# Deformable convolution, attention and expert block: lower hats shared with GpSimd, products cut at the image's edge, one expert choice for both token groups

### What does this kernel compute?

```python
# x: (8, 16, 16, 32); conv: 8 groups of 4 channels, 9 points each
def block(x):
    x = x + deform_conv(group_norm(x))        # below
    t = tokens(x)                              # 8 images x 256 tokens x 32
    n = layer_norm(t)
    t = t + softmax(n @ n.T) @ n               # attention per image
    n = layer_norm(t)
    p, i = top_k(softmax(n @ router_w + router_b), 2)     # of 8 experts
    p = p / sum(p)
    return t + sum_k p[k] * (n @ expert_w[i[k]] + expert_b[i[k]])

def deform_conv(x):
    img = pad(x @ w_in + b_in, 1)
    f = gelu(layer_norm(depthwise3x3(x) + dw_b) * ln_g + ln_b)
    offset, mask = f @ w_off + b_off, softmax(f @ w_msk + b_msk)   # over 9 points
    # bilinear samples of img at grid point + offset; zero outside
    return sum_points(mask * sample(img, offset)) @ w_out + b_out
```

### What was edited?

GpSimd forms the lower hats of chunks 0 and 1 as absolute offset minus upper hat; ScalarE keeps chunks 2 and 3. VectorE makes the first weight row ahead of the last chunk's middle hats. Products skip the rows that lie outside the image, and the two first tap buffers get zeros there once. The image's transposes move ahead of the coefficients. Scores are issued image by image, with each group's transposes. The values carry an added 1, so that the channel sum of the weighted values gives the softmax's denominator; the row sums go. The router and the experts take the centred tokens, and the deviation is multiplied in after them. The choice is made once for all 16 token tiles; expert sums are split between GpSimd and VectorE, and TensorE adds the first group's. Semaphore declarations and part of the removed lines are cut here.

```diff
-VECTOR_PAIRS = ((0, 0), (0, 1), (1, 0), (0, 2), (1, 1), (1, 2))
+VECTOR_PAIRS = ((0, 0), (1, 0), (0, 1), (0, 2), (1, 1), (1, 2))
 POOL_PAIRS = ((2, 0), (2, 1), (2, 2))
-PAIRS_OF_ROW = (((0, 0),), ((0, 1), (1, 0)), ((0, 2), (2, 0), (1, 1)), ((2, 1), (1, 2)), ((2, 2),))
+PAIRS_OF_ROW = (((0, 0),), ((1, 0), (0, 1)), ((0, 2), (2, 0), (1, 1)), ((2, 1), (1, 2)), ((2, 2),))
...
-WARM = {"start": 5, "group sums": 5, "squares": 4, "normalised": 1, "hats": 26, "layer norm": 0,
-        "projection weights": 1, "token norm": 12, "lnT": 2, "second norm": 3,
-        "second norm, last group": 6, "ln2T": 2}
+WARM = {"start": 5, "group sums": 5, "squares": 4, "normalised": 1, "hats": 22, "layer norm": 5,
+        "projection weights": 1, "token norm": 11}
...
+        ACT_LOWER = (2, 3)
         COEF = (0, 2)
         MY = (4, 5)
         SAMPLED, SPARE = 6, 7
         CONV_OUT = PV = 3
         SCORE = (3, 4, 5, 6, 7, 0, 2, 1)
-        EXPERT = (7, 0, 5, 6)
+        EXPERT = (7, 5, 6, 1, 0, 2, 5, 6)
+        GATE_T = 7
+        POOL_SUMS = ((0, 0, 2), (1, 0, 2), (1, 2, 3))
+        VECTOR_SUMS = ((0, 2, 4), (1, 3, 4))
+        def pixels_of(ty):
+            lo, hi = max(0, K - 1 - ty), min(H, H + K - 1 - ty)
+            return lo, hi
...
-            g.memset(images[96:128, 3:5, :, :, :], 0.0).then_inc(edges_ready, 1)
+            then(g.memset(images[96:128, 3:5, :, :, :], 0.0))
+            for ty in range(K - 1):
+                ins = g.memset(taps[:, ty, :, :, 0:NI * pixels_of(ty)[0]], 0.0)
+            ins.then_inc(edges_ready, 1)
...
+                if ch not in ACT_LOWER:
+                    g.wait_ge(upper_ready, ch + 1)
+                    g.tensor_tensor(hat[:, :, 0, j], absoff[:, :, j], hat[:, :, 2, j], ALU.subtract).then_inc(pool_lower_ready, 1)
             g.wait_ge(probs_ready, NCH)
-            g.wait_ge(lower_ready, NCH)
+            g.wait_ge(lower_ready, len(ACT_LOWER))
+            g.wait_ge(pool_lower_ready, NCH - len(ACT_LOWER))
...
-            rows_for_vector(1, 2, 3, 4)
+            rows_for_vector(1)
+            g.wait_ge(last_hats, 1)
+            g.wait_ge(middle_ready, NCH - 1)
+            rows_for_vector(2, 3, 4)
...
+                t = slice(ga * GT, (ga + 1) * GT)
+                g.wait_ge(tok_normed, ga + 1)
+                g.tensor_scalar(tok_q[:, t, :], tok_ln[:, t, :], 1.0, None, ALU.add).then_inc(values_ready, 1)
+                g.tensor_scalar(tok[:, t, :], tok[:, t, :], -1.0, None, ALU.add).then_inc(values_ready, 1)
+            for ga in range(GA):
+                t = slice(ga * GT, (ga + 1) * GT)
                 g.wait_ge(att_ready, ga + 1)
-                t = slice(ga * GT, (ga + 1) * GT)
+                g.wait_ge(values_ready, 2 * ga + 2)
                 g.tensor_tensor(tok2[:, t, :], att[:, t, :], tok[:, t, :], ALU.add).then_inc(tok2_ready, 1)
...
+            g.wait_ge(rtotal_ready, 1)
+            g.wait_ge(chosen, 1)
+            g.tensor_tensor(gate[:, :, :], second[:, :, :], bcast(top[:, 4, :], 2, NE), ALU.mult).then_inc(gate_ready, 1)
+            for ga, q0, q1 in POOL_SUMS:
+                g.wait_ge(gated_ready, ga * GI + q1)
+                x = gated[:, ga, q0:q1, :, :, :].rearrange("p q h e c -> p (q h) (e c)")
                 for n in (NE * C // 2, NE * C // 4):
                     then(g.tensor_tensor(x[:, :, 0:n], x[:, :, 0:n], x[:, :, n:2 * n], ALU.add))
-                g.tensor_tensor(moe[:, ga, q:q + 2, :, :].rearrange("p q h c -> p (q h) c"), x[:, :, 0:C], x[:, :, C:2 * C],
+                g.tensor_tensor(moe[:, ga, q0:q1, :, :].rearrange("p q h c -> p (q h) c"), x[:, :, 0:C], x[:, :, C:2 * C],
                                 ALU.add).then_inc(pair_summed, 1)
...
-                            ins = pe.matmul(pbank(SAMPLED, NJ, c * NJ), taps[:, ty % SLOTS, tx, c, :], ident,
+                            last = NI * pixels_of(ty)[1]
+                            ins = pe.matmul(ps[0:last, SAMPLED, c * NJ:(c + 1) * NJ], taps[:, ty % SLOTS, tx, c, 0:last], ident,
...
-            pe.wait_ge(lower_ready, 1)
-            keep_warm(SPARE, WARM["hats"])
+            pe.wait_ge(abs_ready, 1)
+            for c in range(GC):
+                ins = pe.transpose(pbank(SPARE, P, c * P), image[:, c, :], ident)
+            ins.then_inc(image_T, 1)
+            keep_warm(SAMPLED, WARM["hats"])
             add_weights(0)
             add_weights(1)
             add_taps(0)
             add_weights(2)
             pe.wait_ge(over_ready, 1)
+            pe.wait_ge(x_proj_ready, 1)
...
+                pe.wait_ge(lnT_ready, ga + 1)
+                for q in range(GI):
+                    for h in range(HALVES):
+                        ins = pe.matmul(pbank(SCORE[ga * GI + q], 2 * P, h * 2 * P), lnT[q * C:(q + 1) * C, ga, h, :],
+                                        lnT[q * C:(q + 1) * C, ga, :, :], start=True, stop=True)
+                    ins.then_inc(scores_done, 1)
+            def weighted(ga):
+                pe.wait_ge(exp_done, (ga + 1) * GI)
+                pe.wait_ge(values_ready, 2 * ga + 1)
                 for h in range(HALVES):
                     for q in range(GI):
...
+                        ins = pe.matmul(ps[q * C:(q + 1) * C, PV + ga, 0:HALVES * P], tok_q[:, ga * GT + h * GI + q, :],
                                         probs[:, ga * GI + q, h, :], start=(h == 0), stop=(h == HALVES - 1))
...
             def router(ga):
                 pe.wait_ge(ln2T_ready, ga + 1)
                 for h in range(HALVES):
-                    ins = pe.matmul(pbank(1, GI * NE, h * GI * NE), ln2T[:, ga, h, :], router_bd[:, :, :],
-                                    start=False, stop=True, skip_group_check=True)
+                    ins = pe.matmul(pbank(PV + ga, GI * NE, h * GI * NE), ln2T[:, ga, h, :], router_bd[:, :, :],
+                                    start=True, stop=True)
                 ins.then_inc(logits_done, 1)
             def residual(ga):
-                g = slice(ga * GT, (ga + 1) * GT)
-                total = pbank(PV + ga, GT * C)
                 pe.wait_ge(tok2_ready, ga + 1)
...
+                pe.wait_ge(logits_kept, ga + 1)
+                pe.matmul(pbank(PV + ga, GT * C), ident, tok2[:, ga * GT:(ga + 1) * GT, :], start=True, stop=False,
+                          skip_group_check=True)
+            def turn_gates():
+                pe.wait_ge(gate_ready, 1)
+                pe.wait_ge(gated_ready, 1)
+                for ga in range(GA):
+                    ins = pe.transpose(ps[0:GT * NE, GATE_T, ga * P:(ga + 1) * P], gate[:, ga * GT:(ga + 1) * GT, :], ident)
+                ins.then_inc(gateT_done, 1)
+            def chosen_bias(ga):
+                pe.wait_ge(gateT_ready, 1)
+                return pe.matmul(pbank(PV + ga, GT * C), gateT[:, ga, :], expert_b_bd[:, :, :], start=False, stop=(ga == 1),
+                                 skip_group_check=True)
+            def total(ga, q0, q1):
+                return pbank(PV + ga, GT * C).rearrange("p (h q c) -> p h q c", h=HALVES, q=GI)[:, :, q0:q1, :]
+            def experts(n):
+                ga, q = n // GI, n % GI
+                if n >= 6:
+                    pe.wait_ge(gated_ready, n - 4)
+                for h in range(HALVES):
+                    ins = pe.matmul(pbank(EXPERT[n], NE * C, h * NE * C), ln2T[q * C:(q + 1) * C, ga, h, :],
+                                    expert4[q * C:(q + 1) * C, :, :], start=True, stop=True)
+                ins.then_inc(experts_done, 1)
             for ga in range(GA):
                 pe.wait_ge(tok_normed, ga + 1)
                 channels_first(2 - ga, tok_ln, ga).then_inc(lnT_done, 1)
-            keep_warm(7, WARM["lnT"])
-            for ga in range(GA):
-                pe.wait_ge(lnT_ready, ga + 1)
                 scores(ga)
...
+            weighted(0)
+            att_to_tokens(0)
+            weighted(1)
+            pe.wait_ge(tok2_centred, 1)
+            channels_first(2, tok_c, 0).then_inc(ln2T_done, 1)
+            att_to_tokens(1)
             pe.wait_ge(late_ready, 4)
-            router_bias()
-            pe.wait_ge(tok2_normed, 1)
-            channels_first(2, tok2_ln, 0).then_inc(ln2T_done, 1)
             router(0)
...
+            pe.wait_ge(tok2_centred, 2)
+            channels_first(2, tok_c, 1).then_inc(ln2T_done, 1)
             router(1)
-            experts(1)
+            for n in range(6):
+                experts(n)
             residual(0)
             residual(1)
+            turn_gates()
+            experts(6)
+            experts(7)
+            chosen_bias(1).then_inc(bias_done, 1)
+            chosen_bias(0)
+            pe.wait_ge(pair_summed, 1)
+            pe.wait_ge(vector_summed, 1)
+            pe.matmul(total(0, 0, GI), ident, moe[:, 0].rearrange("p q h c -> p h q c"), start=False, stop=True,
+                      skip_group_check=True).then_inc(residual_done, 1)
...
+                if ch == NCH - 1:
+                    lower_hats(ch)
                 magnitudes(ch)
```

(162 more changed lines are left out.)

120 lines of the change are left out of this document (14 added, 106 removed).

### Where does the old version spend its time?

One profiled execution on the slowest core, in us unless ns is written; L12 is line 12 of the kernel. 1 busy time (PEld: TensorE's weight loads), 2 busy tenths in 40 slices (PEclk: granted clock), 3 DMA queues, 4 the chain that ended last, 5 costly groups with the idle time before them and its releaser, 6 DMA issues.

```text
span 94.4 us, 1576 instructions
## 1 busy us (share of the span) xinstructions
PE 74.9 (79%) x597; PEld 63.4 (67%) x597; DVE 66.4 (70%) x127; ACT 31.1 (33%) x66; POOL 44.4 (47%) x73
## 2 busy tenths in 40 slices
PE   2999993999999997979999949794468857958900
PEld 2996992899999886969999839672125646822400
DVE  2056105237968899999899356856996789999970
ACT  0552016946891564200004021509923501011000
POOL 6038999942224999999950000000030302990720
PEclk9999999858999999999999999999999999555555
DMA  0412420287000000000000000000000000000032
GB/s 4 113 39 55 92 33 14 59 247 198 0 0 0 3 7 0 3 0 0 0 7 3 0 0 0 0 0 7 0 0 0 0 0 0 0 0 0 3 56 56
DMA packets 5115, 2.36 MB, mean 25 GB/s; under 512 B 4290, under 2 KB 4643, under 8 KB 5107
## 3 DMA queue, kind: packets, MB, share of 16 engines
q1 hardware_dynamic: 4675, 2.06, 9.4%
q10 hardware_dynamic: 432, 0.20, 0.7%
HBM read 0.81 MB, written 0.26 MB: 11 GB/s over the span
## 4 chain that ended last, share of the span: by engine, by line
DVE 43%; PE 36%; ACT 11%; issue 5%; POOL 2%; DVEq 0%; POOLq 0%
PE ps L593 10%; PE ps L493 6%; DVE image_all L944 6%; DVE att_d L1092 5%; PE ps L564 5%; DVE image_all L1140 5%; DVE prod L288 4%; PE ps L531 4%; PE ps L581 3%; ACT absoff L781 2%; DVE prod L1175 2%; ACT hat L785 2%; DVE l_rest L1119 2%; ACT L764 1%; PE ps L648 1%
## 5 line engine op out<-in xcount | busy, mean ns | idle before, releaser
L493 PE MATMUL ps<-wide_ident 128*128 128x128 f32 x134 | 18.5, 291 | 1.8 <-POOL wide_ident L368 1.8
L493 PEld LDWEIGHTS ps<-wide_ident 128*128 128x128 f32 x134 | 16.9, 202 | 3.0 <-POOL wide_ident L368 1.8
L944 DVE TENSOR_TENSOR image_all<-ps,images 128x1024 f32<-128x1024 f32 (+3 forms) x8 | 14.2, 1807 | 0.4 <-PE ps L581 0.4
L477 POOL TENSOR_TENSOR prod<-prod,tok 128x256 f32<-128x256 f32 x2 | 1.9, 966 | 23.5 <-DVE prod L1099 23.5
L593 PE MATMUL ps<-wide_ident,image_all 128*128 128x128 f32 x100 | 11.9, 274 | 1.2 <-DVE image_all L944 1.2
L593 PEld LDWEIGHTS ps<-wide_ident,image_all 128*128 128x128 f32 x100 | 10.9, 141 | 1.7 <-DVE image_all L944 1.7
L484 POOL TENSOR_TENSOR image_all<-image_all 128x512 f32<-128x512 f32 (+1 forms) x6 | 6.0, 996 | 8.9 <-DVE image_all L1140 8.6
L581 PE MATMUL ps<-wide_ident,prod 128*128 128x128 f32 x81 | 9.8, 274 | 0.2 <-DVE prod L288 0.2
L581 PEld LDWEIGHTS ps<-wide_ident,prod 128*128 128x128 f32 x81 | 8.9, 141 | 0.7 <-DVE prod L288 0.7
L284 POOL TENSOR_TENSOR my<-prob,hat 128x384 f32<-128x384 f32 x8 | 7.9, 1010 | 2.3 <-DVE ps L284 2.3
L288 DVE TENSOR_TENSOR prod<-ps,hat 128x1152 f32<-128x1152 f32 x6 | 7.9, 1351 | 0.4 <-ACT ps L802 0.3
(11 more groups left out here) (171 smaller groups left out, 130.2 us busy)
## 6 DMA issues: line engine op xcount, KB each, us to landing
images<-images SPq DMA_DIRECT2D x2, 300.0 KB, 4.2
images<-images SPq DMA_DIRECT2D x2, 280.0 KB, 3.6
x_tok<-in_x SPq DMA_DIRECT2D x4, 64.0 KB, 2.4
out_dram<-prod SPq DMA_DIRECT2D x3, 64.0 KB, 2.2
x_rows<-in_x SPq DMA_DIRECT2D x1, 128.0 KB, 2.8
x_rows<-in_x ACTq DMA_DIRECT2D x1, 128.0 KB, 3.2
expert<-in_expert_w SPq DMA_DIRECT2D x4, 32.0 KB
out_dram<-prod ACTq DMA_DIRECT2D x1, 64.0 KB, 2.5
```

The costliest lines, as they stand in the source:

```text
L493: pe.matmul(pbank(bank, P), ident, ident, start=True, stop=True)
L944: v.tensor_tensor(taps[:, ty % SLOTS, t0:t1, :, :], bcast(coef_rows(ty, t0, t1).rearrange("p (t j) -> p t j", j=P), 2, GC), images[:, t0:t ...
```

### How long did it take before?

| what | value |
|---|---|
| time, median of 3 runs (lowest to highest) | 97.44 us (96.24 to 99.28) |
| profiled execution: its time, its span | 96.1 us, 94.4 us |
| PE busy | 74.9 us (79%) |
| DVE (VectorE) busy | 66.4 us (70%) |
| ACT (ScalarE) busy | 31.1 us (33%) |
| POOL (GpSimd) busy | 44.4 us (47%) |
| chain that ended last, by engine | DVE 43%, PE 36%, ACT 11%, issue 5%, POOL 2% |
| products (L944) on DVE | 14.2 us in 8 |
| PE warm-up matmuls (L493) | 18.5 us in 134 |
| row sums (L1092) on DVE | 5.1 us in 8 |
| gated experts (L1140) on DVE | 5.0 us in 8 |

### Did it help?

Run time went down by 6.6%.

The changed kernel takes 90.34 us (median of 4 runs, 90.25 to 90.95), the kernel before beside it 98.25 us (median of 4, 96.24 to 99.28). The ratio, 0.934 with an interval of 0.922 to 0.946, leaves out the two slow runs of the kernel before (99.05 and 99.28 us), and the means that it compares, 96.84 and 90.47 us, lie 6.4 us apart. The profiled executions are 94.4 and 88.5 us long, 5.9 us apart.

The account below looks back on a forecast made before the run. The prediction took the limiting engine to change from stage to stage and summed by stage: 0.6 + 0.4 + 0.5 + 0.4 + 1.7 + 1.0 + 0.8 = 5.4 us off 97.4, so 92.0 us, between 90.0 and 95.0.

Parts of the forecast that it names:

- the choice, the serial expert sums and the lost warm-ups together: Expert part: two choices become one over twice the tokens; less longer operations, serial sums and lost warm-ups, net 0.8 us.
- Warm-ups hold the projection's clock: Projection: added warm-up matmuls ahead of the layer norm's transposes may keep the clock up; at most 1.1 us, counted 0.6.
- Fewer hats on ScalarE and an earlier first row: Hat stage: dropping two of ScalarE's lower hats, with the first weight row made before the last hats, brings about 0.4 us.
- Fewer rows in the first products: Products: rows cut from the first two save 0.5 us of VectorE ahead of TensorE, so TensorE starts earlier.
- image transposes out of that stretch: Products: the image transposes leaving this stretch were 0.44 us of the chain; counted 0.4 us.
- Exponentials earlier by scores per group and image by image: Attention: scores per group and image by image let the exponentials begin about 1.7 us earlier.
- Row sums off the chain: Attention: row sums, 2.48 us on the chain at one place, give way to a 256-element sum per group; counted 1.0 us.
- GpSimd's sums slowing VectorE: Choice of experts: the slowed VectorE operation beside GpSimd's sums, 1.19 us for 64 elements, disappears; within the net 0.8 us.
- The strongest way to a slower kernel: From the scores on: half clock adds about 4 us, merged choice delays gated products 2 us, 98 us; slower has chance 0.03.

Follow-up runs that it names:

- The part of the change behind the convolution alone: Kernel before with only the new token norm and score order, added 1, centred tokens, one choice and split expert sums; 92.23 us.
- The convolution's part alone: Kernel before with only shared lower hats, early first weight row, added warm-ups, cut products and moved image transposes; 95.19 us, ratio 0.969.

### Why the total came out and several of its terms did not

The forecast was 92.0 us with a range of 90.0 to 95.0; 90.34 us lies inside, near its lower end. The forecast gains add up to 5.4 us; the two profiled spans lie 5.9 us apart, the times that the ratio compares 6.4. That the total came so near is in part luck, as the terms missed in both directions.

**Main cause: the choice of two experts is made once for both token groups.** With the choice split by group again and the rest of the change kept, the kernel took 93.71 us instead of 90.34, and from the start of the choice to the last result 16.1 us instead of 13.05 (before: 16.8). A merged choice takes 4.8 us, two separate ones 3.8 and 4.2 in that kernel, since an operation over 128 elements takes 0.29 us where one over 64 takes 0.22. So merging is worth 3.1 to 3.4 of some 6 us. The Trainium skill, in "VectorE: DVE Perf Modes", section "The TRN2 errata — SBUF-src ops pay a fixed extra latency per instruction", says that operations that read SBUF pay a fixed cost per instruction, a single large tile once and many small tiles each time; the trace agrees, as twice the elements cost 0.07 us more. The forecast counted the choice, the serial expert sums and the lost warm-ups together as a net 0.8 us; from the first exponential to the last result the change gained 3.35. This was the term most under-sized. Merging has a price that the forecast did not count: the choice waits for the second group's logits and begins 10.86 us after the first exponential, before 10.44. In the kernel with the split choice the first choice waited in the same way. So a split choice that starts with the first group's logits, 1.65 us sooner, was not measured, and beside it merging may be worth less.

**Both halves of the kernel carry the gain, the convolution's half not in every execution.** The part of the change behind the convolution alone took 92.23 us, 3.5 us under the quickest of seven executions of the kernel before beside it. The convolution's part alone took 93.37 and 94.62 us in two executions, 3.0 us under the kernel before (ratio 0.969), but 95.75 and 96.02 in two others. By the traces the gains are 3.2 us and, up to the token norm, 3.0. In the execution of 96.02 us the second was partly lost in the old attention stage: when the granted clock fell to 0.50 there, its token norm came 2.96 us earlier and its choice only 1.36. Five warm-up matmuls alone, put into the kernel before ahead of the projection, put the samples 1.63 us ahead in the profile and moved the time by nothing (ratio 1.000). There the old warm-ups and the router's bias, 1.28 and 0.61 us at half clock, stood ahead of the transposes that the choice waited for. At a clock of 1.00 they took 0.83 and 0.43 us in the kernel before and were not on its chain. The new order has neither: behind the weighted values its chain has no matmul. Its stretch from choice to last result takes 13.05 us with the clock at 0.50 during the choice, and 13.04 with it at 1.00 from 71 to 76 us of a choice that ended at 76.7 (in the kernel with all lower hats on ScalarE). This was not in the forecast. What ends last in the changed kernel is now GpSimd's expert sums, on the chain from 77.21 to 83.6 us.

**Warm-ups hold the projection's clock, at most 1.1 us and counted as 0.6: the size was too small and the cause is not shown.** Between the two profiles the faster projection is worth 1.62 us (the end of the last upper hat, 9.53 against 7.91 us after the first projection matmul), because VectorE needs 1.52 us a chunk, not 1.7, and both slow chunks counted. The forecast's own figures, 4.9 us for two chunks that VectorE could make at 1.7 us each, leave 1.5 us and not 1.1. That the warm-ups do it is not settled. The clock stayed at 1.00 in all six profiles with them; but in two of four without them it stayed as well, without them the changed kernel took 90.61 us, and alone in the kernel before they changed its time by nothing. The runs fit a fall that comes only when an execution begins its projection early: of the four that began it before 18 us, the two with the warm-ups kept the clock and the two without lost it. That is a correlation in few profiles, and why the clock fell stays open. In "TensorE: Matmul & The Clock Gate", section "Part 1: The HAM clock gate (the "warmup" mystery)", the Trainium skill says that the number of matmuls at the low clock varies between executions of one kernel; no run here shows that for one kernel, as each has one profile, but of two kernels with the same code ahead of the projection one had a clock of 0.50 to 0.87 in it from 18.0 to 21.5 us (the kernel before) and the other 1.00.

**Fewer hats on ScalarE and an earlier first row, 0.4 us: wrong.** With all lower hats back on ScalarE the first weight product came after 9.74 us against 9.81. Only the order of the first row is left, 0.16 us (from the last upper hat to that product 1.90 us, before 2.06).

**Fewer rows in the first products, 0.5 us, and image transposes out of that stretch, 0.4: right together, at 1.19.** From the first weight product to the samples it takes 23.62 us in place of 24.81; TensorE stayed full for 11.98 of 12.00 us. No run took the two apart.

**Exponentials earlier by scores per group and image by image, 1.7 us: mechanism half right, 0.94 measured.** The first group's scores begin after 4.4 us of token norm in place of 5.4. But issuing them image by image did not start the first exponential early: it still waited for the group's 16 score matmuls, 1.14 us on the chain, as before (1.11).

**Row sums off the chain, 1.0 us: wrong.** With the row sums put back the end came 0.13 us later in the trace, and the time was 91.15 us instead of 90.34; most of the difference in the profiled execution is a later start and time outside the span. With the sums the chain runs over them (3.7 us), without them over ScalarE's exponentials (4.73 us), which run at the same time. So a line's place on the chain was not its worth: a second way beside it was nearly as long.

**GpSimd's sums slowing VectorE: right, and small in the new form.** Before, during the second choice, one operation took 1.19 us and three others 0.5 to 0.6 instead of 0.22, 1.9 us in all. With the choice split in the changed kernel only one took 0.63, as GpSimd had one sum to make beside it; in the merged choice none was stretched. The Trainium skill's "SBUF — State Buffer", section "Who interferes with whom", says that a VectorE instruction with two SBUF inputs contends with a GpSimd instruction that reads SBUF; the trace agrees: the stretched operations all had two such inputs, and the reductions beside them stayed at 0.22.

**Not foreseen: 1.09 us lost behind the last result, at the stores.** Both groups' results are now ready together, 84.4 to 84.5 us, and one queue issues three of the four stores one after another, until 86.49 us; from the last result to the end it takes 4.43 us, before 3.34. This is read from the trace; no run changed the stores.

**The strongest way to a slower kernel** was held to be a TensorE at half clock without its warm-ups, from the scores on. The clock did fall, to 0.50, but only from about 71 us on, and the chain behind that has no matmul on it.

### What carries over to other kernels?

A chain of small vector operations can be worth making once over all the data, even if the data of the first half must wait: here twice the elements cost 0.07 us on an operation of 0.22. A step's share of the chain is not what its removal brings, as a second way beside it may be nearly as long: the row sums' 3.7 us on the chain were worth 0.13. Before crediting a gain in an early stage, test that the stages behind keep it: here 1.63 us in the profile brought nothing ahead of a tail that was sensitive to TensorE's clock. Warm-up matmuls between dependent steps can become part of the chain when the clock is down in spite of them: six of them were off it at a clock of 1.00 and took 1.28 us of it at 0.50.

### What did the runs show of the hardware?

Two levels of the clock appear in the same code in different executions: the projection without added warm-ups ran at 0.63 and 0.69 in one profile and at 1.00 in another, the attention stage of the old form at 1.00 in one (68.4 to 74.2 us) and at 0.50 in another (70.3 to 74.0). On one chip the executions of the kernel before with a mean granted clock of 0.88 to 0.89 had spans of 95.4 to 95.9 us, those with 0.92 to 0.94 had 93.9 to 94.8 us. GpSimd needs 1.43 us for a subtraction of two SBUF tensors of 128 x 576 and 0.67 for an operation with one such input; ScalarE's hat of that size takes 0.65.
